# Scaled copies of the normalised input written by ScalarE instead of VectorE

**Profile.** One profiled execution on the slowest core, in us unless ns is written; L12 is line 12 of the kernel. 1 busy time (PEld: TensorE's weight loads), 2 busy tenths in 40 slices (PEclk: granted clock), 3 DMA queues, 4 the chain that ended last, 5 costly groups with the idle time before them and its releaser, 6 DMA issues.

```text
span 684.1 us, 13415 instructions
## 1 busy us (share of the span) xinstructions
PE 603.5 (88%) x4105; PEld 538.8 (79%) x4105; DVE 500.7 (73%) x1506; ACT 467.2 (68%) x1450; POOL 365.6 (53%) x726
## 2 busy tenths in 40 slices
PE   1779999999999999999999875899999885199995
PEld 1568988988988898889999765677878675199995
DVE  6899999999999999999999976754454676200111
ACT  5789999999999999999999963522232462122221
POOL 1588786787877877877777616800000134712222
PEclk9999999999999999999999996999999998589998
DMA  8852000000000000000004306550000571481000
GB/s 307 313 91 34 1 2 1 2 1 2 1 2 1 2 1 3 1 1 2 2 1 170 103 1 234 187 181 1 0 1 1 202 319 35 125 226 65 16 18 16
DMA packets 17478, 45.73 MB, mean 67 GB/s; under 512 B 2518, under 2 KB 11298, under 8 KB 14976
## 3 DMA queue, kind: packets, MB, share of 16 engines
q1 hardware_dynamic: 15296, 39.63, 16.4%
q0 software_dynamic: 2112, 5.25, 3.3%
HBM read 40.13 MB, written 7.10 MB: 69 GB/s over the span
## 4 chain that ended last, share of the span: by engine, by line
PE 66%; DVE 19%; POOL 5%; ACT 4%; issue 4%; DMA 1%; POOLq 0%; SPq 0%; DVEq 0%; ACTq 0%
PE PS L1239 10%; PE PS L1366 8%; PE PS L1266 6%; PE PS L1242 6%; PE PS L1516 6%; PE PS L1384 5%; PE PS L1527 5%; PE PS L1280 5%; PE PS L1258 4%; PE PS L1289 4%; PE PS L1273 3%; DVE heads L849 2%; DVE st L842 2%; PE PS L1375 1%; DVE nmax L836 1%
## 5 line engine op out<-in xcount | busy, mean ns | idle before, releaser
L434 POOL TENSOR_TENSOR sm<-sm,consts 128x6 f32<-128x6 f32 (+3 forms) x76 | 127.4, 1676 | 6.0
L422 POOL TENSOR_TENSOR sm<-st 128x6 f32<-128x6 f32 (+3 forms) x76 | 18.2, 240 | 197.9 <-DVE st L1076 92.4
L1239 PE MATMUL PS<-WL,XQ 128*128 128x256 f32 x384 | 100.7, 298 | 10.1 <-DVE WL L827 7.9
L545 ACT ACTIVATE prob<-PS,nmax 128x128 f32<-128x128 f32 x256 | 93.9, 424 | 7.5 <-DVE nmax L836 7.4
L1239 PE MATMUL PS<-WH,XQ 128*128 128x256 f32 x384 | 95.4, 284 | 0.0
L849 DVE TENSOR_SCALAR heads<-heads,sm 128x128 f32<-128x128 f32 x320 | 87.6, 340 | 0.3 <-POOL sm L434 0.2
L1239 PEld LDWEIGHTS PS<-WL,XQ 128*128 128x128 f32 x384 | 73.8, 192 | 12.1 <-issue 8.2
L842 DVE BATCH_NORM_STATS2 st<-heads 128x6 f32<-128x128 f32 x384 | 80.0, 276 | 3.5 <-ACT heads L533 2.8
L579 ACT ACTIVATE CAT<-PS,rsm 128x128 bf16<-128x128 f32 x256 | 77.8, 454 | 5.1 <-PE PS L1280 4.7
L1239 PEld LDWEIGHTS PS<-WH,XQ 128*128 128x128 f32 x384 | 74.1, 193 | 0.0
L1266 PE MATMUL PS<-KT,QT 128*128 128x128 f32 x512 | 69.7, 280 | 4.0 <-ACT prob L545 4.0
(11 more groups left out here) (195 smaller groups left out, 1508.3 us busy)
## 6 DMA issues: line engine op xcount, KB each, us to landing
WI<-wiwo SPq DMA_DIRECT2D x8, 1024.0 KB, 8.6
WO<-wiwo SPq DMA_DIRECT2D x8, 1024.0 KB, 11.0
wraw<-wqkv SPq DMA_DIRECT2D x7, 768.0 KB, 9.6
W<-w SPq DMA_DIRECT2D x3, 1408.0 KB, 7.6
WX<-wkvx SPq DMA_DIRECT2D x8, 256.0 KB, 10.3
WP<-wproj POOLq DMA_DIRECT2D x4, 512.0 KB, 5.2
ein<-zeros SPq DMA_DIRECT2D x16, 80.6 KB, 1.9
eres<-zeros SPq DMA_DIRECT2D x16, 80.0 KB, 1.9
```

The lines of the kernel that those rows point to most:

```text
L434: tt(rows(8, 1), rows(9, 1), const(0, 1), ALU.pow).then_inc(hrstd, 1)
L545: last = nc.scalar.activation(prob[:, g % 2, j], pS[:, j], ACT.Exp, bias=nmax[:, g % 2, j:j + 1], accum_out=psum_[:, g % 2, j:j + 1])
L1239: mm(pP[:, at // 512, at % 512:at % 512 + 256], XQ[:, b % 2, t, k], W[:, g, k, at:at + 256], start=(k == 0 and W is WL), stop=(k == KD - 1 ...
```

**Old kernel.**

| what | value |
|---|---|
| median of 3 runs | 684.32 us (682.74 to 687.41) |
| the profiled execution's own time | 685.9 us |
| its span | 684.1 us |
| mean granted TensorE clock | 0.961 |
| busy: PE, DVE, ACT, POOL | 603.5, 500.7, 467.2, 365.6 us |
| chain that ended last: PE, DVE, POOL, ACT | 66%, 19%, 5%, 4% |
| 91 to 343 us: PEld at L1273 waited for DVE prob L855 | 8.3 us in 16 waits |
| 91 to 343 us: PE at L1273 waited for DVE prob L855 | 1.9 us in 5 waits |
| 91 to 343 us: ACT at L545 waited for DVE nmax L836 | 4.8 us in 16 waits |

**Task.**

```python
def _div_clamp_fp8(x, scale):
    y = jnp.clip(x.astype(jnp.float32) / scale, -FP8_MAX, FP8_MAX)
    y = y.astype(jnp.bfloat16).astype(jnp.float32)
    return _fp8_roundtrip(y)

ln_out = _ln(hidden_states, ln_w, ln_b)               # (x - mu) * rsqrt(var + EPS) * w + b
q = _fp8_linear_pertensor(ln_out, wq, wq_scale, q_in_scale).reshape(b, s, g, hpg, d)
k = _fp8_linear_pertensor(ln_out, wk, wk_scale, k_in_scale).reshape(b, s, g, d)
v = _fp8_linear_pertensor(ln_out, wv, wv_scale, v_in_scale).reshape(b, s, g, d)
qx = _fp8_linear_pertensor(ln_out, wqx, wqx_scale, qx_in_scale).reshape(b, s, g, hpg, d)
```

**Patch.** ScalarE writes `qy` in bfloat16 from PSUM with eight activations (four scales by two halves), each with its own scale and bias column. The columns are worked out once by VectorE (`rw`). `lnT` and VectorE's two multiplications per batch go; where `lnT` was waited for, `qy` is. The activations wait for the last `XQ` of the batch before (`xq_done`), since `qy` is one buffer.

```diff
-        lnT = place("lnT", [P, KD, P], F32)
+        rw = place("rw", [P, 2, 4, KD], F32)
...
-            def prep_lnT(c):
-
-                wait(act, qi_y, 2 * c)
-                for k in range(KD):
-                    last = nc.scalar.activation(lnT[:, k], pTk[:, 256 + P * k:256 + P * k + P], ACT.Identity,
-                                                scale=param("ln_w", k), bias=param("ln_b", k))
-                last.then_inc(lnT_done, 1)
+            def prep_scale(c):
+
+                wait(act, xq_done, c)
+                act.wait_ge(rsc_done, 1)
+                for t in range(4):
+                    for k in range(KD):
+                        last = nc.scalar.activation(qy[:, 256 * t + P * k:256 * t + P * k + P],
+                                                    pTk[:, 256 + P * k:256 + P * k + P], ACT.Identity,
+                                                    scale=rw[:, 0, t, k:k + 1], bias=rw[:, 1, t, k:k + 1])
+                last.then_inc(qi_y, 1)
...
@@ both calls on ScalarE (before the pipeline, and in the step "T")
-                        prep_lnT(c)
+                        prep_scale(c)
...
@@ VectorE
-            nc.vector.reciprocal(rsc[:, :], param("in_scale")).then_inc(rsc_done, 1)
+            nc.vector.reciprocal(rsc[:, :], param("in_scale")).then_inc(rs_done, 1)
+            dve.wait_ge(rs_done, 1)
+            for i, name in enumerate(("ln_w", "ln_b")):
+                last = nc.vector.tensor_tensor(rw[:, i], rsc[:, :].rearrange("p (t k) -> p t k", t=4),
+                                               param(name, 0, KD).unsqueeze(1).broadcast_to([P, 4, KD]), ALU.mult)
+            last.then_inc(rsc_done, 1)
...
@@ prep_norm
-                wait(dve, lnT_done, c)
+                wait(dve, qi_y, c)
...
-            def prep_scale(c, h):
-                dve.wait_ge(lnT_done, c + 1)
-                dve.wait_ge(rsc_done, 1)
-                nc.vector.tensor_tensor(qy[:, 512 * h:512 * h + 512].rearrange("p (t k s) -> p t k s", t=2, k=KD),
-                                        lnT[:, :, :].unsqueeze(1).broadcast_to([P, 2, KD, P]),
-                                        rsc[:, 4 * h:4 * h + 4].rearrange("p (t k) -> p t k", t=2).unsqueeze(3)
-                                        .broadcast_to([P, 2, KD, P]), ALU.mult).then_inc(qi_y, 1)
-
             def prep_clip(c):
-                dve.wait_ge(qi_y, 2 * c + 2)
+                dve.wait_ge(qi_y, c + 1)
                 clip(qy[:, :], qi_clip)
...
@@ before the pipeline
             split_low(0)
-            prep_scale(0, 0)
-            prep_scale(0, 1)
             prep_clip(0)
...
@@ TensorE, transpose_heads
-                    pe.wait_ge(lnT_done, c)
+                    pe.wait_ge(qi_y, c)
```

More of the change, by code:

```diff
@@ L249, in flamingo @@
                              "qaff_done", "gate_done")]
+        rs_done = sem("rs_done")
         wh_done, wl_done = sem("wh_done"), sem("wl_done")
-        (ln_stats, n2_done, lnT_done, qi_y, qi_clip, qi_and, qi_m, qi_t, xq_done, res_done) = [
-            sem(n) for n in ("ln_stats", "n2_done", "lnT_done", "qi_y", "qi_clip", "qi_and", "qi_m", "qi_t",
+        (ln_stats, n2_done, qi_y, qi_clip, qi_and, qi_m, qi_t, xq_done, res_done) = [
+            sem(n) for n in ("ln_stats", "n2_done", "qi_y", "qi_clip", "qi_and", "qi_m", "qi_t",
                              "xq_done", "res_done")]
@@ L606, in _ @@
             act.wait_ge(first_T_done, 1)
-            prep_lnT(0)
+            prep_scale(0)
             split_high(1)
@@ L913, in prepare @@
             def prepare(n):
-                for name in ("stats", "norm", "scale0", "scale1", "clip", "and", "magic", "add", "finish0", "finish1"):
+                for name in ("stats", "norm", "clip", "and", "magic", "add", "finish0", "finish1"):
                     c = prep_at(n, name)
@@ L922, in prepare @@
                         prep_norm(c)
-                    elif name in ("scale0", "scale1"):
-                        prep_scale(c, int(name[-1]))
                     elif name == "clip":
```

**Outcome.** The kernel now needs 1.5% more time.

The kernel after takes 694.58 us (median of 4 runs, 693.1 to 696.43), the kernel before 683.55 us in the same comparison. The ratio is 1.0152 with a 95% interval of 1.0122 to 1.0182: slower by 1.5%, outside the forecast range. The profiled execution itself took 693.26 us.

The account below looks back on a forecast made before the run. TensorE was taken to set the pace, with VectorE and ScalarE nearly full. Seven batches gaining about 0.4 us each (3 us), less a loss before the pipeline, gave net about 2.3 us faster: 682 us, range 676 to 689.

Parts of the forecast that it names:

- TensorE bounds, and VectorE still stops it: Pipeline: TensorE, busy 49.3 of 50 us, sets the pace; VectorE's normalised probabilities come 0.38 us late in some steps.
- cap of 0.7 us per batch: Pipeline: the most a lighter VectorE can give back is TensorE's idle time, 0.7 us per batch.
- The reservation that overlapped matmuls may hide more: Pipeline: TensorE's overlapped matmuls may hide as much again as its 0.7 us of idle time per batch.
- ScalarE's addition: 1.6 to 2.5 us per batch: Batch preparation: eight activations of 2.5 to 3.4 us replace a 0.87 us pair, a net 1.6 to 2.5 us.
- Its delay therefore falls mostly into slack: Pipeline: ScalarE's added work fits mostly its 1.7 us idle per batch and steps without VectorE's multiplications; some delays exponentials.
- a gain of about 0.4 us per batch: Seven batches prepared inside the pipeline: each gives 0.2 to 0.9 us, about 0.4, so 3 us.
- A loss of 0.3 to 1.2 us: Before the pipeline: eight activations replace a pair and two multiplications, losing 0.3 to 1.2 us, less what weight splitting hides.
- The way to the other side: Pipeline: ScalarE paces at 50.8 us, late exponentials and head copies cost 1 us in seven batches: 692 us; slower chance 0.13.

**Why the prediction was wrong.**

**The main cause.** The change gives ScalarE six more activations per batch, 2.06 us, in a pipeline where ScalarE had 1.2 us of idle time in a batch of 46.4 us. With six such activations added to the kernel before, and nothing else changed, the time rose by 1.6% (695.98 against 684.58 us), as much as with the change (1.5%). With VectorE's relief kept and the six left out, the kernel took 678.68 us, 0.9% faster than before. So the change buys 0.9% and pays about 2.5% (1.0152 / 0.9907 = 1.025). In the trace the payment is TensorE's and VectorE's wait for late exponentials: once per batch TensorE stands still for 1.46 us, where the kernel before shows no such wait in its steady batches.

**TensorE bounds, and VectorE still stops it.** Held in part. TensorE waited for VectorE's probabilities before. But the prediction's cap of 0.7 us per batch on what a lighter VectorE can give, read from TensorE's visible idle time, was too low. With the relief alone a steady batch went from 46.38 to 45.34 us, and TensorE's busy time fell from 45.68 to 45.27 us with the same matmuls. The reservation that overlapped matmuls may hide more was right. Most of this gain cannot be had together with a full ScalarE: with the six activations added, VectorE's relief shortened a steady batch only from 47.70 to 47.42 us.

**ScalarE's addition: 1.6 to 2.5 us per batch.** Right: 2.06 us. (Its upper end took two activations as 0.87 us; four such pairs make 3.5 us, not the 3.4 that it used.) The activations follow each other at 0.34 us (2.74 us for eight). That is less than half of 0.87 us, since the recorded lengths of neighbours overlap. The Trainium skill (ScalarE: Activation LUTs, section "What ACT_TABLE_LOAD costs") gives an activation of N columns with one per-partition operand about 280 ns + 0.833 N ns, 93 ns more for a second one, and an overlap of 93 ns back to back. By that page an estimate for 128 columns is 0.39 us; the trace has 0.34 us, and the measurement decides. Both say that most of such a small activation is fixed cost: in the trace of the kernel before, two activations of 256 columns, for the queries, take 0.90 us from start to next start (247.37 to 248.27), so 128 columns more add only about 0.11 us each. VectorE had done the same four copies in two instructions of 0.68 us.

**The step that failed: "Its delay therefore falls mostly into slack".** The prediction set ScalarE's addition of 1.6 to 2.5 us against 1.7 us of idle time on ScalarE, and counted 50 us as one batch. A batch is 46.38 us, ScalarE is busy for 45.18 of it, and 1.2 us are free. Even the central value of the forecast addition was larger than that. It then booked a gain of about 0.4 us per batch, where a steady batch lost 1.04 us (47.42 against 46.38). The relief could not pay for it: in the steady batches VectorE and TensorE wait together for the late exponentials, 1.59 and 1.46 us once per batch, and outside that wait TensorE is idle for only 0.2 us of the batch (47.42 - 45.75 - 1.46), so it cannot make it up.

**How the addition became time.** Two things work together, and neither explains it alone. First, ScalarE is full: in the kernel after it is busy for 46.95 of 47.42 us, and 46.95 is by itself more than the 46.38 us that a batch took before. With the eight activations spread over three steps and nothing else changed, steady batches stayed at 47.47 us. Second, each step has a deadline: scores, maxima, exponentials, and the next scores into the same PSUM bank. With copies of the values left out at other places, 1.6 us per batch of ScalarE's busy time, and the eight still in a row, a batch took 46.89 us, and TensorE still stopped 1 us before the scores. With both, spread and lighter, it took 46.50 us, not the 45.3 us of the relief alone. TensorE's wait for late exponentials, 0.64 us once per batch, is one part of the remaining 1.2 us. It comes behind the second group of three activations and not behind the first, so ScalarE's delay from one step is still there in the next: the little idle time that it has lies in other steps. What the rest is made of was not isolated, and no run spreads the activations over all eight steps of a batch.

**Before the pipeline, and at its start.** A loss of 0.3 to 1.2 us was forecast ahead of the pipeline. None shows: VectorE clips the first batch's copies from 10.8 us on, 10.9 before, and the transposition for batch 1, a few steps into the pipeline, starts at 39.96 us, 40.52 before. In the traces of all these kernels that start lies between 39.77 and 41.59 us, so a loss of a few tenths would not be seen there.

The preparation of batch 1, booked like the others, was the dearest: ScalarE still splits weights there. Its window grew from 20.50 to 23.12 us, the next, with the preparation of batch 2, from 45.63 to 47.36. With batch 1 alone kept light, the first of the two took 19.03 us, the second stayed at 47.52, and the kernel took 690.44 us, 0.74% over the kernel before instead of 1.52%. Part of the 23.12 us is a slower TensorE. It stood still for 2.92 us for late exponentials (1.06 before), and then its granted clock was 0.50 for 6.4 us, where the kernel before had 1.00. The prediction did not have the clock in its sum. How long this window is differs from trace to trace: two further kernels with the same eight activations in a row for batch 1 took 20.09 and 20.15 us for it, and in both the granted clock was 1.00 from 49 us on. So the traces do not settle the start's share. The times say 4 to 5 us (ratios of 1.0152 and 1.0128 with the eight for batch 1, 1.0074 with two), with intervals of about 2 us on each.

**The way to the other side.** It was named with its mechanism: ScalarE becomes the pacing engine, the exponentials come late, 1 us in each of seven batches, 692 us. That is what happened, at 694.58 us. It was given too little weight (0.13). The 1 us was set and not added up from rows, so that the steady batches lost 1.04 us is in part luck. It missed the dearer start.

The Trainium skill (Perfetto Trace Analysis, section "Optimizing Scalar/DVE Operations") says that where VectorE is saturated, moving work to ScalarE may make sense. VectorE was busy for 45.70 of 46.38 us, but the runs show the "may" failing because ScalarE, at 45.18 us, was within 0.5 us of it. The same section says that grouping into larger operations can improve throughput on a saturated engine. The change went the other way: four instructions (two that wrote `lnT`, 0.68 us together, and two multiplications, 1.37 us) became eight small ones of 2.74 us. No run here compares grouped and ungrouped work on one engine.

**What to carry to other kernels.**

Before moving work between two engines, take the period of the loop from the trace (two occurrences of the same instruction), and hold the receiver's busy time plus the addition against it. Here 45.18 + 2.06 = 47.2 us against 46.4 us already said "slower", and a batch came out at 47.4 us. Passing this test is not enough: with three activations added, 45.18 + 1.03 = 46.2 us, a batch still grew from 46.38 to 46.65 us. Free time on the receiver counts only if it lies near the place where the work is put and ahead of its next deadline: taking 1.6 us away in other places brought 0.5 us back. An engine's visible idle time is not a cap on what a lighter neighbour can give where matmuls overlap.

**What was not expected of the hardware.**

ScalarE's instructions look longer in the trace while it lags: in the kernel before the exponentials took 0.37 us where it had waited, and 0.48 to 0.50 us right after a preparation, and in the kernel after up to 0.65 us. Their starts stay 0.34 us apart all the same. In these rows a longer instruction goes with a backlog and not with a slower engine; the distance between starts is what it costs. Matmuls, too, took less busy time per batch in the kernel with VectorE's relief alone, where TensorE waited least (45.27 against 45.68 us for 339 of them).

A stop of TensorE can cost more than its own length. Behind the stop of 2.92 us at the start of the pipeline its granted clock was 0.50 for 6.4 us, and eight matmuls took 2.05 us instead of 1.13. In another trace a stop of 2.16 us at the same place left the clock at 1.00.
